# Four graph layers on 50,000 nodes: fetches, powers and sums moved between stages and engines

## The diff under test

In the first convolution one place of the four tiles of a group is fetched in a step and not two, and the indices of gathers and fetch are staged by one copy out of a table made ahead of it; the second convolution fetches the other three. In the second and third convolutions the power of every step is split: the third's own norm has one in each step, and the two norms of the side lane share one every second step. The residual sum of the third moves up to the second place in VectorE's step, and its norm is applied one step later. The side lane's affine step of the second convolution goes from GpSimd to VectorE. In the attention the skip product is one matmul of 512 columns with features on the partitions, then turned by four transposes; the gate goes into the factors (`rest` is the sum times `(1 - g) / den`, `gated` is the skip times `g`), so that one addition mixes them; the positive part becomes a sum on GpSimd (`plus`), with the PReLU as `aff + (1 - a) * relu(-aff)`; and the order of the work in the step is new on TensorE, ScalarE and VectorE.

```diff
-FETCHED = TILES // 2
+FIRST_FETCHED = 1
@@ places
+                for n, index in enumerate((e.src, e.dst)):
+                    dve.tensor_copy(e.first_index[:, :, n * TILES:(n + 1) * TILES], by_group(index))
+                dve.tensor_copy(e.first_index[:, :, 2 * TILES:], by_group(e.src_place)[:, :, 0:FIRST_FETCHED])
@@ conv_pass
-    fetch_from = 0 if first_layer else FETCHED
+    fetch_from, FETCHED = (0, FIRST_FETCHED) if first_layer else (FIRST_FETCHED, TILES - FIRST_FETCHED)
@@ conv_pass, gpsimd
                     if first_layer:
-                        stage_place(g, s)
-                        pool.tensor_copy(at_own[s][:, :], e.dst[:, cols])
-                        pool.tensor_copy(at_src[s][:, :], e.src[:, cols]).then_inc(S["staged"], 1)
+                        pool.tensor_copy(at_first[s][:, :], e.first_index[:, bass.ds(g, 1), :].rearrange("p o k -> p (o k)"))\
+                            .then_inc(S["staged"], 1)
...
-                    if not first_layer and (not isinstance(i, int) or i >= 4):
-                        wait_alone(pool, S["passed"], S["spread"], i - 3)
-                        pool.tensor_tensor(root[u % 2][:, :, :], spread[u % 2][:, :, :], power[:, :, :], ALU.pow)\
-                            .then_inc(S["root"], 1)
+                    g = live(i, 9)
+                    if g is not None and last_layer:
+                        s = (u - 9) % 4
+                        wait_alone(pool, S["passed"], S["spread"], g + 1)
+                        pool.tensor_tensor(root[s][:, :], spread[s][:, :], power[:, 0, :], ALU.pow).then_inc(S["root"], 1)
+                    m = lane(11, 3)
+                    if m is not None and not first_layer:
+                        s = ((u - 11) % 4) // 2
+                        wait_alone(pool, S["passed"], T["spread"], m + 1)
+                        pool.tensor_tensor(n_root[s][:, :, :], n_spread[s][:, :, :], power[:, :, :], ALU.pow)\
+                            .then_inc(T["root"], 1)
...
-                    m = lane(13)
-                    if m is not None and not first_layer:
-                        s = ((u - 13) % 4) // 2
+                    m = lane(14)
+                    if m is not None and last_layer:
+                        s = ((u - 14) % 4) // 2
+                        wait_from(pool, T["affine"], m)
                         affine(pool, T, c, m, n_normed, n_gam, n_aff[s])
@@ conv_pass, scalar (the same for both halves of `rows`)
-                    g = live(i, 5)
+                    g = live(i, 6)
                     if g is not None and last_layer:
-                        s = (u - 5) % 4
+                        s = (u - 6) % 4
                         act.wait_ge(S["shift"], g + 1)
@@ conv_pass, vector: moved from behind the factors of the norms to behind the scan of ownT
+                    g = live(i, 4)
+                    if g is not None and last_layer:
+                        s = u
+                        dve.wait_ge(S["x_in"][s], landed(g, s, 4, 16))
+                        dve.wait_ge(S["h_turned"], g + 1)
+                        wait_from(dve, S["rows"], g - 3)
+                        dve.tensor_tensor(res[s][:, :], b_rows[:, :], x_rows[s][:, :], ALU.add).then_inc(S["residual"], 1)
...
-                    else:
-                        wait_alone(dve, S["passed"], S["root"], i)
-                    g = live(i, 5)
+                    g = live(i, 6)
                     if g is not None and last_layer:
-                        s = (u - 5) % 2
+                        s = u % 2
+                        wait_alone(dve, S["passed"], S["root"], g + 1)
                         wait_alone(dve, S["passed"], S["rows"], g - 1)
...
+                    m = lane(10)
+                    if m is not None and not last_layer:
+                        s = ((u - 10) % 4) // 2
+                        wait_from(dve, T["affine"], m)
+                        affine(dve, T, c, m, n_normed, n_gam, n_aff[s])
@@ attention_pass, gpsimd
-                        affine(pool, S, c, g, normed[s], gam[s], aff[s])
...
+                        pool.wait_ge(S["affine"], g + 1)
+                        wait_from(pool, S["residual"], g - 1)
+                        pool.tensor_tensor(plus[s][:, :], aff[s][:, :], x1_rows[(u - 7) % 4][:, :], ALU.add)\
+                            .then_inc(S["plus"], 1)
@@ attention_pass, tensor
-                        wait_from(pe, S["diff"], g)
-                        for j in range(TILES):
-                            cols = slice(j * P, (j + 1) * P)
-                            pe.matmul(b_skip[:, cols], own[:, cols], c.wskip[:, :], start=True, stop=False)
-                            last = pe.matmul(b_skip[:, cols], c.ones[0:1, :], c.bskip_row[0:1, :], start=False, stop=True)
-                        last.then_inc(S["skipped"], 1)
...
+                        pe.wait_ge(S["skipT"], g + 1)
+                        wait_from(pe, S["gated"], g)
+                        transpose_tiles(pe, b_skip, skipT[s], c).then_inc(S["skipped"], 1)
...
+                    g = live(i, 2)
+                    if g is not None:
+                        wait_from(pe, S["skipT"], g)
+                        if live(i, 0) is not None:
+                            pe.wait_ge(S["src_done"], g + 3)
+                        pe.matmul(b_src[:, :], c.wskip[:, :], ownT[(u - 2) % 4][:, :], start=True, stop=True)\
+                          .then_inc(S["skip_product"], 1)
@@ attention_pass, scalar
+                        act.wait_ge(S["gate"], g + 1)
+                        act.wait_ge(S["skipped"], g + 1)
+                        wait_from(act, S["mixed"], g - 1)
+                        for j in range(TILES):
+                            cols = slice(j * P, (j + 1) * P)
+                            last = act.activation(gated[s][:, cols], b_skip[:, cols], ACT.Identity, scale=gate[s][:, j:j + 1])
+                        last.then_inc(S["gated"], 1)
...
+                        act.activation(skipT[u % 2][:, :], b_src[:, :], ACT.Identity, bias=c.bskip[:, :]).then_inc(S["skipT"], 1)
@@ attention_pass, vector
+                        dve.tensor_scalar(keep[s][:, :], th[s][:, :], -0.5, 0.5, ALU.mult, ALU.add).then_inc(S["keep"], 1)
+                        dve.wait_ge(S["keep"], g + 1)
+                        dve.tensor_tensor(share[s][:, :, :], rden[s][:, :, :], over_features(keep[s][:, :], HEADS), ALU.mult)\
+                           .then_inc(S["share"], 1)
...
+                        dve.tensor_tensor(rest[s][:, :].rearrange("p (h f) -> p h f", f=HEAD),
...
-                        dve.tensor_tensor(diff[s][:, :], b_skip[:, :], rst[s][:, :], ALU.subtract).then_inc(S["diff"], 1)
...
-                        for j in range(TILES):
-                            cols = slice(j * P, (j + 1) * P)
-                            mix = dve.scalar_tensor_tensor(mixed[s][:, cols], diff[s][:, cols], gate[s][:, j:j + 1],
-                                                           rst[s][:, cols], ALU.mult, ALU.add)
-                        mix.then_inc(S["mixed"], 1)
+                        dve.tensor_tensor(mixed[s][:, :], rest[s][:, :], gated[s][:, :], ALU.add).then_inc(S["mixed"], 1)
```

More of the change, by code:

```diff
@@ L91, in lane_of, with lane @@
     def lane_of(i):
-        def lane(lag):
+        def lane(lag, more=0):
             m = i - lag
-            return m // 2 if m % 2 == 0 and 0 <= m // 2 < LANE_GROUPS else None
+            return m // 2 if m % 2 == 0 and 0 <= m // 2 < LANE_GROUPS + more else None
         return lane
@@ L126, in tiles, with by_group @@
     return ap.rearrange("p (j f) -> p j f", j=TILES)
+def by_group(index):
+    return index[:, :].rearrange("p (g j) -> p g j", j=TILES)
 def over_features(ap, width):
@@ L865, in conv_pass @@
                 sb(n, [P, GROUP]) for n in "n_rows n_again n_mixed n_aff n_neg n_res n_x2".split())
-            spread, root = sb("spread", [P, 3, TILES]), sb("root", [P, 3, TILES])
-            power = sb("power", [P, 3, TILES], slots=1)[0]
+            spread, root = sb("spread", [P, TILES], slots=4), sb("root", [P, TILES], slots=4)
+            n_spread, n_root = sb("n_spread", [P, 2, TILES]), sb("n_root", [P, 2, TILES])
+            power = sb("power", [P, 2, TILES], slots=1)[0]
         def norm(name):
@@ L966, in fetched, with fetch @@
                         .then_inc(S["place_read"], 1)
-                def fetch(g, s, s8):
+                def fetch(g, s, index):
                     wait_alone(pool, S["passed"], S["place_read"], g - 3)
@@ L1001, in step @@
                             for g in range(fetch_ahead):
-                                fetch(g, g, g)
+                                fetch(g, g, at_place[g])
                             fetched(0, 0)
@@ L1164, in lane_norms @@
                     m = lane(8)
-                    if m is not None:
+                    if m is not None and some[0] > 0:
                         s = ((u - 8) % 4) // 2
[L1167 to L1172, removed]
```

(81 more changed lines are left out.)

242 lines of the change are left out of this document (117 added, 125 removed).

## The program it belongs to

```python
def layer0(x):                                   # three convolutions
    def conv(h, l):
        x_i, x_j = h[dst], h[src]
        m = mlp(concat([x_i, x_j - x_i]), phi[l])
        agg = segment_sum(m, dst) / deg
        return mlp(agg, psi[l])
    pr = x @ proj_w + proj_b
    h = relu(conv(x, 0)) + pr
    h = relu(conv(h, 1)) + h
    return conv(h, 2)

def layer1(feat):                                # attention, 4 heads of 32
    q, k, v = feat @ Wq + bq, feat @ Wk + bk, feat @ Wv + bv
    a = einsum(q[src], k[dst]) / sqrt(32)
    ex = exp(a - segment_max(a, dst)[dst])
    rst = segment_sum(ex / segment_sum(ex, dst)[dst] * v[src], dst)
    skip = feat @ Wskip + bskip
    g = sigmoid(concat([skip, rst, skip - rst]) @ Wgate + bgate)
    rst = layernorm(g * skip + (1 - g) * rst) * gamma + beta
    return where(rst > 0, rst, prelu_a * rst)

x = layernorm(x + layer0(x))
x = layernorm(x + layer1(x))                     # then two graph convolutions
```

## Where the time went without the edit

| what | value |
|---|---|
| time, median of 3 (lowest to highest) | 9241.79 us (9240.51 to 9252.39) |
| time of the profiled execution | 9244.96 us |
| its span, and mean granted clock of TensorE | 9243.3 us, 0.82 |
| TensorE matmul busy | 7533.0 us (81%) |
| VectorE busy | 6350.5 us (69%) |
| ScalarE busy | 4186.0 us (45%) |
| GpSimd busy | 6066.7 us (66%) |
| HBM traffic | 147 GB/s over the span |

### Profiler output for the unedited kernel

How to read it: one execution, slowest core, us unless ns; L and a number is a source line. 1 busy time by engine, 2 the same in 40 slices (tenths; PEclk the granted TensorE clock), 3 DMA queues, 4 the chain that set the end, 5 groups by cost and what they waited for, 6 DMA issues and landing times. The chain is left out here.

```text
span 9243.3 us, 141006 instructions
## 1 busy us (share of the span) xinstructions
PE 7533.0 (81%) x25143; PEld 3832.3 (41%) x25143; DVE 6350.5 (69%) x19105; ACT 4186.0 (45%) x8728; POOL 6066.7 (66%) x6527
## 2 busy tenths in 40 slices
PE   4788888788887888886899999979987779975554
PEld 1344444344443433333566666644432225532222
DVE  7334334355555677776899999978888879875555
ACT  0455555355555565556344444445543335530000
POOL 0677777688887665655555555558865556667777
PEclk8899999899998999998667776769975559975555
DMA  1577776444444444443222222238777768863332
GB/s 26 162 218 218 217 218 213 136 143 144 146 145 129 124 129 129 133 128 110 73 74 74 75 77 74 74 101 231 231 197 185 185 181 272 271 196 104 104 105 83
DMA packets 1346913, 1349.53 MB, mean 146 GB/s; under 512 B 310215, under 2 KB 958020, under 8 KB 1346764
## 3 DMA queue, kind: packets, MB, share of 16 engines
q1 hardware_dynamic: 1203420, 1110.74, 39.3%
q0 software_dynamic: 137984, 235.27, 10.8%
q10 hardware_dynamic: 5360, 1.99, 0.1%
HBM read 828.51 MB, written 528.35 MB: 147 GB/s over the span
## 5 line engine op out<-in xcount | busy, mean ns | idle before, releaser
L980 POOL DMA_INDIRECT conv_src_rows<-t_h,conv_at_src x784 | 819.0, 1045 | 233.0 <-issue 196.7
L1008 POOL TENSOR_TENSOR conv_root<-conv_spread,conv_power 128x12 f32<-128x12 f32 x218 | 543.5, 2493 | 492.0 <-DVE conv_spread L554 462.2
L1713 ACT ACTIVATE gcn_y<-bank 64x512 f32<-64x512 f32 (+1 forms) x392 | 233.0, 594 | 1364.1 <-PE bank L1650 1364.1
L1212 ACT ACTIVATE conv_phi<-bank,phi_b 128x512 f32<-128x512 f32 x588 | 404.3, 688 | 810.0 <-PE bank L1088 810.0
L1072 PE MATMUL bank<-conv_mean,psi_w 128*128 128x512 f32 x1176 | 585.3, 622 | 124.0 <-ACT conv_convT L1258 124.0
L1087 PE MATMUL bank<-conv_srcT,w_src 128*128 128x512 f32 x1176 | 643.2, 630 | 13.9 <-issue 8.7
L1635 PE MATMUL bank<-ident,gcn_summed 128*128 128x128 f32 (+1 forms) x1568 | 339.1, 357 | 353.6 <-DVE gcn_summed L1755 344.6
L1088 PE MATMUL bank<-conv_ownT,w_own 128*128 128x512 f32 x1176 | 618.6, 608 | 0.0
L1317 DVE SCALAR_TENSOR_TENSOR conv_hT<-bank,proj_b,conv_convT 128x512 f32<-128x512 f32 x98 | 73.6, 751 | 759.6 <-ACT conv_convT L1258 759.6
L1650 PE MATMUL bank<-gcn_degree,l_row 1*64 1x512 f32 (+1 forms) x784 | 589.1, 840 | 0.0
L1649 PE MATMUL bank<-gcn_agg,gcn_w 128*128 128x512 f32 (+2 forms) x784 | 579.7, 831 | 0.0
(11 more groups left out here) (340 smaller groups left out, 20081.9 us busy)
## 6 DMA issues: line engine op xcount, KB each, us to landing
conv_inv<-inv_count SPq DMA_DIRECT2D x294, 256.0 KB
t_h<-conv_rows SPq DMA_DIRECT2D x196, 256.0 KB
t_h<-conv_n_h SPq DMA_DIRECT2D x196, 256.0 KB, 2.9
gcn_mask<-same_next SPq DMA_DIRECT2D x392, 128.0 KB
gcn_res_rows<-t_x SPq DMA_DIRECT2D x196, 256.0 KB
conv_mask<-same_prev SPq DMA_DIRECT2D x196, 128.0 KB
conv_n_columns<-x_columns SPq DMA_DIRECT2D x98, 256.0 KB, 6.0
conv_n_rows<-x SPq DMA_DIRECT2D x98, 256.0 KB, 6.1
```

The costliest lines, as they stand in the source:

```text
L980: pool.indirect_dma_start(rows_[:, j * D:(j + 1) * D], None, table[:, :], bass.IndirectOffsetOnAxis(ap=index[:, j:j + 1], axis=0))\
L1008: pool.tensor_tensor(root[u % 2][:, :, :], spread[u % 2][:, :, :], power[:, :, :], ALU.pow)\
```

## Forecast, written ahead of the run

GpSimd bounds the first two convolutions, a GpSimd-TensorE ring the third, VectorE attention; TensorE is the convolutions' floor after. Savings of 108, 98, 170 and 118 us, together 494 off 9,242, give 8,750 us, between 8,560 and 8,970.

## Timing with the edit

New time over old: 0.9601, so faster.

The kernel after takes 8880.55 us (median of 4 runs, 8872.48 to 8885.47) against 9247.09 us before, a ratio of 0.9601 with a 95% interval of 0.9585 to 0.9618: 367 us less, inside the range that was forecast and 130 us above the 8,750 us in it. What was forecast for each stage is another matter.

| stage | before, us | after, us | difference | forecast |
|---|---|---|---|---|
| first convolution | 1397 | 1225 | -172 | -108 |
| second convolution | 1314 | 1164 | -150 | -98 |
| third convolution | 1426 | 1121 | -305 | -170 |
| attention | 1773 | 2029 | +256 | -118 |
| graph convolutions | 3068 | 3076 | +8 | 0 |

The account below looks back on a forecast made before the run.

Parts of the forecast that it names:

- First and second convolution: GpSimd sets steps of 13.8 and 12.7 us before, TensorE 12.7 and 11.7 after; 108 and 98 us saved.
- the margin that was added for waits: First and second convolution: steps taken as 12.7 and 11.7 us, over TensorE work of 12.3 and 11.2 us.
- Third convolution: Transposes wait 2.6 us a step for VectorE's late residual sum; making it early cuts 14.2 to 12.4 us, 170 us saved.
- TensorE's floor of 11.6 us: Third convolution: with the sum early and the power out of the ring, TensorE's 11.6 us a step is the limit.
- the 0.8 us put on top: Third convolution: the step was taken as 12.4 us, over TensorE's floor of 11.6 us.
- the step of the forecast that failed: Attention: VectorE, busy 0.95, loses 1.46 us of work a step; the step falls from 17.4 to 16.2 us, 118 us saved.
- the next step of the forecast: Attention: after VectorE loses 1.46 us of work, the step follows it down to 16.2 us.
- the strongest way to a slower end: Attention: TensorE's clock falls from 0.71 toward 0.5, step 22 us, costing 450 us; total 9,480 us; chance of slower 0.06.

## Afterwards

### Why the forecast was right in its sum, and wrong about the attention

**The outcome.** The kernel went from 9247 to 8881 us. The three convolutions gained 172, 150 and 305 us because TensorE, which had waited there for GpSimd and for VectorE, became their only limit: it is busy 223.9 to 231.0 of 231 us at a granted clock of 1.00 in windows of all three. The attention lost 256 us, from 1773 to 2029. With the convolutions changed and the attention left as it was, the convolutions took the same 1225, 1165 and 1122 us. That the sum came out in the range of the forecast, 130 us above its 8,750, is luck: the convolutions gave 626 us where 376 were forecast, the attention cost 256 us where a gain of 118 was forecast, and the two errors partly cancel.

**First and second convolution: right mechanism, gain too small.** The forecast was that GpSimd sets the step before (its indirect DMAs idle only for issue) and TensorE after, with 12.7 and 11.7 us a step, 0.4 and 0.5 us above the 12.3 and 11.2 us of work counted for TensorE. The steps are 12.07 us (58 in 700 us) and 11.1 us (81 in 900 us), below even the work counted. TensorE waits for nothing in the first and 0.3 us a step in the second (22.8 us in 900 us, for the sum that VectorE makes of the layer's result), so the margin that was added for waits was too large. The work itself was counted too high from a busy time before the change; in the second convolution the product with the mean, for one, took 664 ns a matmul there and takes 593 now. The gains are 172 and 150 us in place of 108 and 98. That GpSimd held these stages is read from the traces; no run put the second fetch or the power back alone.

**Third convolution: right ring, gain too small.** The forecast was that TensorE's transposes wait for a residual sum that VectorE makes late, and that making it early is worth 170 us. The wait fell from 145.5 to 2.1 us in 800 us, and the stage gained 305 us. With the sum alone moved back behind the norm factors, the stage took 1316 us in place of 1121: 195 us of the gain hang on its place. The forecast took 12.4 us a step, and the step is 10.8. Two terms were mis-sized: TensorE's floor of 11.6 us, taken from its busy time before, and the 0.8 us put on top, as TensorE now hardly waits. That busy time was itself stretched: a matmul of the product with the gathered rows took 675 ns on average there and takes 593 now, at full clock throughout. (The forecast's own 14.2 and 12.4 us a step give 176 us and not the 170 it stated.)

**Attention: the step of the forecast that failed.** It said that VectorE, busy 95%, sets the step of 17.4 us, so 1.46 us less of VectorE's work would give 1.2 us. VectorE's work did shrink, by 95 us over the stage (1636.7 to 1541.8), where 1.46 us in 98 steps would be 143. What failed is the next step of the forecast, that VectorE's work still sets the pace after the change. The new order closed a ring across TensorE, ScalarE and VectorE of 20.5 us, longer than any engine's work. In it TensorE begins a step with `v` and the scores, which need `q` and the product with it; these stand behind ScalarE's copy of `x1`, and that copy waits for TensorE's last transposes of the step before. A busy share of 95% told which engine had been the limit, not what a new order would make the limit.

**The main cause of the attention's loss: in each step the new order makes TensorE wait 4.9 us, and the work behind that wait, through which the ring runs, is done at half clock.** Two single edits show it. With TensorE's order as changed, but four throwaway matmuls a step in the wait, the granted clock rose from 0.66 to 0.88, and the attention took 1723 us, 306 less. In 43 of 76 steps of that run the stretch from `v` to the last transposes took 5.9 to 6.9 us in place of 11.4, and the step 16.2 us, below the 17.4 of the kernel before; in the 14 steps that ran the stretch at half clock again it took 10.0 to 10.8 us, and the step 19.2. So the new order loses nothing where the clock is full. With the heads' matmuls put ahead of `v` on TensorE again, the attention took 1786 us: 243 of the 256 us come back with all of the new arithmetic in place. TensorE still waits 5.6 us a step there, for VectorE's `rest`, but the heads run ahead of the wait, at full clock, and no longer stand between `v` and the transposes of `x1`. The Trainium skill's page "TensorE: Matmul & The Clock Gate", section "HAM oscillation — how this bites in real kernels", describes a matmul kernel in which a wait for DMA in each turn lets the clock fall, so that the work behind it starts at half rate each time. The trace agrees, for a wait on another engine: `v` takes 2.08 us behind the 4.88 us of waiting, and 1.12 us behind 1.66 us of it in a step with throwaway work.

**What else was considered.** The forecast named a falling clock in the attention as the strongest way to a slower end, with 22 us a step, but not what would lower it. The clock did fall, from 0.71 to 0.66. The lighter skip alone does not lower it: it is in all the runs of the new attention, and with the heads ahead of `v` the clock is 0.75. Nor do only long waits come before a fall: in one step of the kernel before, a pair of the heads' matmuls goes from 0.36 to 0.57 us (at 4839.1 and 4839.7) behind waits of 1.1 us at most. Which of the work lowers the clock was not tested. A stop for the loading of instructions, as the old attention shows behind the changed convolutions (below), is not the cause: the attention of the change loads 17 packets of instructions, as many as that of the kernel before. That `q` alone closes the ring is refuted: copied earlier, it left the time at 8891 us, because VectorE's residual waits for the negative part on ScalarE, behind the same copy of `x1`, and the product with `q` comes behind that residual. With `q` and the negative part both ahead, the attention took 1725 us, in steps of 13.65 and 20.46 us by turns, the long ones with a wait of 5.2 us and half clock behind it. GpSimd's added sum stretches one small operation of VectorE (below), but VectorE waits 3.8 us in the step, so its work does not set it.

**What stays open.** The 110 us of the third convolution that do not hang on the place of the residual sum were not divided between the split power and the later norm. Why long and short steps alternate when `q` and the negative part are both early was not looked into. The graph convolutions, which the change does not touch, take 8 us more, and no run looked for the reason.

### What to carry to other kernels

Before an engine's order in a software pipeline is changed, follow each wait once around all engines and add up the ring: a share of busy time tells the limit of the old order only. Where TensorE has work that needs nothing from the other engines, put it in front of what must wait; if nothing is left to put there, throwaway matmuls in the wait can pay for themselves, as they did here with 303 us. A forecast by stages should be checked by stages, since a sum can come out near while a term has the wrong sign.

### What the runs showed of the hardware that was not expected

- The same instructions in the same order, with `q` and the negative part early, ran in steps of 13.65 and of 20.46 us by turns. In the short one TensorE does the heads at full clock (0.30 us for a pair of weight loads); in the long one it waits 5.2 us for `att_prod` and does them at half clock (0.55 us). A mean clock of 0.70 hides the two.
- An unchanged loop became about 100 us longer in another program: the attention of the kernel before took 1875 us behind the changed convolutions, and 1773 in its own. VectorE stood for up to 4.4 us at the head of each turn of its loop, where it had been 0.5, and the attention loaded 116 packets of instructions, where it had been 17. The Trainium skill's page "Runtime: NRT & Kernel Launch", section "Instruction fetch mechanics", says that a branch to code outside of what the engine holds makes it fetch that code by DMA before it goes on. The packets and the stop agree with that; where the loop lay in memory was not looked at.
- VectorE's addition of the epsilon, on 4 columns, took 799 ns on average in the attention after, and 170 before. It is done twice a step. In the timeline the one begins at 4809.72 while GpSimd's new sum runs (4809.44, for 1.26 us) and ends with it, at 4810.73; the other, of 0.58 us, begins at 4807.06 while GpSimd's product `gam` runs (4806.35, for 1.26 us) and ends with that.
